# Second layer: order of the fourth tile's silu and score product around the inverse of the normalizer

**Profile.** The page is one execution under the profiler, slowest core; times in us unless marked ns, Lnnn a source line. Parts: engine busy times, 40 slices in busy tenths (PEclk is TensorE's granted clock), DMA queues, the critical chain, the costliest instruction groups (busy, mean ns, idle before and its releaser), DMA issues. The chain is left out here.

```text
span 1943.2 us, 41787 instructions
## 1 busy us (share of the span) xinstructions
PE 1794.4 (92%) x11920; PEld 1326.9 (68%) x11920; DVE 1364.1 (70%) x3338; ACT 987.9 (51%) x1887; POOL 653.2 (34%) x825
## 2 busy tenths in 40 slices
PE   3999999999999999968999869999999999999996
PEld 2565665566556665547899857777777777777775
DVE  6888888888888888747644346666666666666665
ACT  1555555555555555535444335555555555555552
POOL 2222222222222222216666533333333333333311
PEclk9999999999999999979999979999999999999998
DMA  2561122221222222205533300000000000000000
GB/s 87 151 198 55 58 65 65 65 62 61 64 65 65 65 65 65 91 1 173 184 90 90 94 28 7 12 11 11 11 11 11 11 11 11 11 11 11 11 6 11
DMA packets 106335, 105.52 MB, mean 54 GB/s; under 512 B 13576, under 2 KB 76424, under 8 KB 106024
## 3 DMA queue, kind: packets, MB, share of 16 engines
q1 hardware_dynamic: 102184, 96.44, 16.6%
q0 software_dynamic: 4096, 8.40, 1.4%
HBM read 58.58 MB, written 46.14 MB: 54 GB/s over the span
## 5 line engine op out<-in xcount | busy, mean ns | idle before, releaser
L523 ACT ACTIVATE probs<-ps_b 128x512 f32<-128x512 f32 (+1 forms) x704 | 364.1, 561 | 346.6 <-PE ps_b L336 339.2
L639 DVE TENSOR_REDUCE neg_part<-ps_a 128x4 f32<-128x512 f32 x640 | 407.6, 684 | 29.3 <-PE ps_a L315 27.7
L778 POOL TENSOR_SCALAR_AFFINE_SELECT probs<-probs 128x512 f32<-128x512 f32 x256 | 163.7, 640 | 564.0 <-ACT probs L523 564.0
L315 PE MATMUL ps_a<-k_z,q_pk 128*128 128x512 f32 x640 | 314.6, 495 | 10.5 <-DVE neg_part L639 10.5
L336 PE MATMUL ps_b<-q_max,k_z 128*128 128x512 f32 (+3 forms) x1024 | 287.3, 336 | 6.4 <-ACT probs L523 5.8
L336 PEld LDWEIGHTS ps_b<-q_max,k_z 128*128 128x128 f32 x1024 | 182.7, 189 | 72.2 <-ACT probs L523 51.3
L352 PE MATMUL ps_o<-probs,v_pk 128*32 128x512 f32 (+3 forms) x2048 | 191.8, 446 | 0.0
L315 PEld LDWEIGHTS ps_a<-k_z,q_pk 128*128 128x128 f32 x640 | 123.4, 193 | 52.1 <-DVE neg_part L639 33.8
L1517 PE MATMUL ps<-xn,phi_k 128*128 128x130 f32 x1024 | 118.5, 276 | 0.0
L1517 PEld LDWEIGHTS ps<-xn,phi_k 128*128 128x128 f32 x1024 | 116.0, 191 | 0.1
L1398 POOL TENSOR_TENSOR qn_lo<-phi_q,qn_hi 128x512 fp32r<-128x512 f32 x64 | 93.8, 1478 | 63.1 <-ACT qn_hi L1615 61.9
(11 more groups left out here) (287 smaller groups left out, 3988.5 us busy)
## 6 DMA issues: line engine op xcount, KB each, us to landing
k_z<-k_scratch SPq DMA_DIRECT2D x256, 48.0 KB
q_pk<-q_scratch SPq DMA_DIRECT2D x256, 48.0 KB
k_scratch<-kq_hi SPq DMA_DIRECT2D x32, 256.0 KB, 2.9
q_scratch<-kq_hi SPq DMA_DIRECT2D x32, 256.0 KB, 3.1
x_sorted<-zeros SPq DMA_DIRECT2D x12, 512.0 KB, 4.8
x_in<-x_sorted SPq DMA_DIRECT2D x24, 256.0 KB, 2.8
y_sorted<-y_go SPq DMA_DIRECT2D x24, 256.0 KB, 2.4
k_scratch<-kq_lo SPq DMA_DIRECT2D x16, 256.0 KB, 2.9
```

The lines of the kernel that those rows point to most:

```text
L315: pe.matmul(bank, q_pk[:, ga, s * P:(s + 1) * P], k_z[:, ga, :, kb * P:(kb + 1) * P], start=kb > s, stop=True, skip_group_check=True).then ...
L523: act.activation(probs[:, s % 2, h0:h0 + heads, 0:n], ps_b[score_bank(B_BANKS, UNITS, g, u)][:, 0:heads * n].rearrange("p (h c) -> p h c", ...
L639: dve.tensor_reduce(neg_part[:, ga % 2, s, :, kb], ps_a[score_bank(A_BANKS, BLOCKS, ga, k)][:].rearrange("p (h c) -> p h c", h=GH), AX.X, ...
L778: pool.affine_select(out=diag, in_=diag, compare_op=ALU.is_ge, fill=0.0, base=0, pattern=[[0, GH], [-1, P]], channel_multiplier=1).then_in ...
```

**Starting point.**

| what | value |
|---|---|
| median of 3 runs | 1943.6 us (1939.25 to 1946.06) |
| profiled execution, its own time | 1944.9 us |
| its span | 1943.2 us |
| PE busy | 1794.4 us (92%) |
| DVE busy | 1364.1 us (70%) |
| ACT busy | 987.9 us (51%) |
| POOL busy | 653.2 us (34%) |
| share of the chain that ended last: DVE reciprocal, L1815 | 3% |
| share of the chain: DVE score product, L1706 | 1% |
| `h` product, L1711: 80 of them, mean, idle before them | 691 ns, 76.3 us, 70.0 of it ended by the silu |

**Reference program.**

```python
# attention of layer 1: 16 heads of 64, 64 random features
phi_q = relu(einsum('bhnd,hdr->bhnr', q, RF)); phi_k = relu(einsum('bhnd,hdr->bhnr', k, RF))
kv = einsum('bhnr,bhnd->bhrd', phi_k, v)
out = einsum('bhnr,bhrd->bhnd', phi_q, kv)
normalizer = einsum('bhnr,bhr->bhn', phi_q, phi_k.sum(axis=2))[..., None] + 1e-6
out = out / normalizer                     # then @ W_out + b_out
# feed-forward of layer 1: 2 shared experts of 64 and 16 routed ones of 32 (two chosen)
out = einsum('tnm,nmd->td', silu(gs) * us, wd_s)
h = silu(einsum('td,edm->tem', flat, wg_r)) * einsum('td,edm->tem', flat, wu_r)
h = h * comb[:, :, None]                   # comb: weights of the two chosen experts, else 0
out = out + einsum('tem,emd->td', h, wd_r)
```

**Patch.** On ScalarE the silu of tile 3 comes ahead of `inv_half` instead of behind it. On VectorE the work of a tile is split into two helpers, and for tile 3 the product of silu and score comes between the reciprocal and `inv_pk`, while its product with up stays behind `inv_pk`. The other tiles, and all other engines, keep their order.

```diff
 ScalarE, body(b)
                         act.copy(kvw[:, 4 * n:4 * n + 4, :], ...).then_inc(s_kva, 1)
+                expert_tile(b, 3)
+                if exists(b):
                     wait(act, s_inv, b, 1, 1, NB)
                     wait(act, s_ipk, b, 1, 0, NB)
                     act.activation(inv_half[:], inv[:], ACT.Identity, scale=low[:, 0:1]).then_inc(s_ihalf, 1)
-                expert_tile(b, 3)
                 expert_tile(b, 4)
 VectorE
-            def experts_tile(b, i):
+            def score_tile(b, i):
+                f = b - 1
+                if exists(f):
+                    wait(dve, s_silu, f, FFN_TILES, i + 1, FFN_TILES * NB)
+                    wait(dve, s_cb, f, FFN_TILES - 1, i, (FFN_TILES - 1) * NB)
+                    dve.tensor_tensor(silu[:, i % 2, :], ps[:, ring_bank("comb", i), :], silu[:, i % 2, :],
+                                      ALU.mult).then_inc(s_hc, 1)
+
+            def hidden_tile(b, i):
                 f = b - 1
                 if not exists(f):
                     return
                 wait(dve, s_silu, f, FFN_TILES, i + 1, FFN_TILES * NB)
                 if i:
-                    wait(dve, s_cb, f, FFN_TILES - 1, i, (FFN_TILES - 1) * NB)
-                    dve.tensor_tensor(silu[:, i % 2, :], ps[:, ring_bank("comb", i), :], silu[:, i % 2, :],
-                                      ALU.mult).then_inc(s_hc, 1)
                     wait(dve, s_hc, f, FFN_TILES - 1, i, (FFN_TILES - 1) * NB)
                 wait(dve, s_up, f, FFN_TILES, i + 1, FFN_TILES * NB)
                 wait(dve, s_dn, f, 1, 0, NB)
                 dve.tensor_tensor(h[:, i, :], ps[:, ring_bank("up", i), :], silu[:, i % 2, :],
                                   ALU.mult).then_inc(s_h, 1)
+
+            def experts_tile(b, i):
+                if i:
+                    score_tile(b, i)
+                hidden_tile(b, i)
 VectorE, body(b)
                     dve.reciprocal(inv[:], norm[:]).then_inc(s_inv, 1)
+                score_tile(b, 3)
+                if exists(b):
                     wait(dve, s_ihalf, b, 1, 1, NB)
                     wait(dve, s_bc, b, 8, 0, 8 * NB)
                     dve.tensor_tensor(inv_pk[:], inv[:], inv_half[:].bitcast(F32), ALU.subtract).then_inc(s_ipk, 1)
-                experts_tile(b, 3)
+                hidden_tile(b, 3)
                 experts_tile(b, 4)
```

**Effect.** New time over old: 0.9958, so close to no change.

| | before | changed |
|---|---|---|
| median | 1944.83 us (1939.25 to 1946.99, 6 runs) | 1934.97 us (1930.95 to 1939.21, 6 runs) |
| profiled execution: span | 1943.2 us | 1933.9 us |
| DVE idle between reciprocal and packed inverse, ended by `inv_half`, all 16 turns | 13.8 us | 5.7 us |
| one turn (reciprocal to reciprocal), the turn read | 48.96 us | 48.27 us |

The ratio of the times is 0.9958, with a 95% interval of 0.9939 to 0.9976, so 8.2 us less (4.7 to 11.9 us) on 1944.83 us; the two medians differ by 9.9 us.

The account below looks back on a forecast made before the run. The prediction took VectorE's path from the reciprocal through the products to the fourth `inv` matmul's bank as the bound, not TensorE. Saving 15 x 0.7 = 10.5 us from 1943.6 us gave 1933.1 us, range 1928.5 to 1939.5.

Parts of the forecast that it names:

- VectorE's queue behind the reciprocal binds, and not TensorE: Second layer, each of 16 turns: the path runs from VectorE's reciprocal through the halves and products behind it; TensorE doesn't bind.
- the bank of TensorE's fourth `inv` matmul: End of the path in each second-layer turn: the matmul needs this bank and would go on at about 1453.25, before at 1453.95.
- the product fits into the idle time and leaves the packed inverse where it was: VectorE's 0.88 us idle after the reciprocal: first product runs from 1449.7 to 1450.4, packed inverse stays at 1450.56.
- the prediction's latest end of the silu: ScalarE, ahead of the half: the silu (0.59 us) can start by 1448.85 and end by 1449.45.
- the last product comes 0.7 us sooner: VectorE behind the packed inverse: three products remain instead of four, the last starting at about 1452.5, 0.7 us earlier.
- the second silu: ScalarE, directly behind the half: gives the last product's other input, comes 0.59 us sooner and doesn't bind.
- all 0.7 us of a turn stay: Rest of each turn: TensorE's work releases all later work, so the 0.7 us was expected to stay, 15 times: 10.5 us.
- The way to a slower kernel: ScalarE: fourth silu waits for a late gate matmul, half 1.1 us late, 0.4 us a turn lost: 1949.6 us; called unlikely.

**Why the prediction was right.**

The main cause of the 9.9 us between the medians (ratio 0.9958): in 15 turns VectorE does one product of 128x512 in the idle time between its reciprocal and the packed inverse (`inv_pk`), instead of behind the packed inverse, where its queue is the path. That makes a turn 0.69 us shorter (48.96 to 48.27 us). "The last product" below is VectorE's last of the four products of tiles 3 and 4, and "the half" is ScalarE's `inv_half`.

- **That VectorE's queue behind the reciprocal binds, and not TensorE.** Right. With one extra product-sized operation behind the packed inverse, which nothing waits for, the changed kernel's turn went from 48.27 to 48.88 us. In the kernel before, the changed one and four variants of it, with turns from 48.03 to 49.26 us, the turn was always 42.06 us longer than the time from the reciprocal's start to the start of VectorE's last product, to within 0.02 us. The prediction named the bank of TensorE's fourth `inv` matmul as what the last product frees. The profile's chain goes that way. TensorE's down matmuls, which the program puts right behind that one, wait for the same product, so the bank is one of two gates, and no run separates them.
- **That the product fits into the idle time and leaves the packed inverse where it was.** Right: the packed inverse started 4.24 us after the reciprocal's start before and after, and the idle time ahead of it fell from 0.88 to 0.34 us. The silu ended at 1446.18, 0.72 us ahead of the reciprocal's end, a wider margin than the 0.22 us that follows from the prediction's latest end of the silu.
- **That the last product comes 0.7 us sooner.** Right in kind, 0.67 us in size. The prediction took 0.7 us from the spacing of the products; the spacing is 0.60 to 0.61 us to the next independent one and 0.71 to 0.77 us to one that reads the result (in the turns read). Before, the steps from the packed inverse to the last product were 0.61, 0.71, 0.61 and 0.72 us, and with the change 0.60, 0.61 and 0.77 us: the dependent step of 0.71 us is gone, and the last step grew by 0.05 us. The growth comes with the change itself. Its helper for the second product waits for the silu once more, between the two products of each routed tile, four times a turn; the page before counts 41787 instructions and the page after 41847. Where nothing else held the second product, VectorE stood 0.03 to 0.04 us between the two in the two kernels without this wait, and 0.08 to 0.11 us in the four with it. No run takes the wait out alone, so this is read from six profiles and not tested; if it holds, the reordering without the wait would give 0.05 us a turn more, some 0.7 us in all.
- **That the earlier silu alone is worth nothing, by being off the path.** The prediction said that the second silu doesn't bind. Moving only the silu ahead of the scaled half gave a turn of 48.97 us against 48.96 us, although TensorE started up 4 0.48 us sooner (the prediction put that silu 0.59 us sooner, a size that was too large and off the path). The profile's chain before the change did run through this silu, so lying on that chain didn't show that a wait was worth removing. The earlier silu is a condition, though: moving only the product, with the silu left behind the half, made VectorE wait 1.27 us for it and the kernel slower, 1952.5 us against 1943.9 us (ratio 1.0043).
- **That all 0.7 us of a turn stay.** Right. The last product came 0.67 us sooner and the turn was 0.69 us shorter; nothing later in the turn took it over. The sum was 15 x 0.7 = 10.5 us and 1933.1 us; the median was 1934.97 us. With the turn's 0.69 us it is 15 x 0.69 = 10.4 us. Of the 1.9 us between forecast and median, 1.2 us is the starting point: the sum began at 1943.6 us, the median of three runs, and six runs gave 1944.83 us.
- **The way to a slower kernel, a late fourth silu that holds the half back,** did not come about: the silu started 0.29 us after ScalarE went idle, as soon as its gate was there, and was done before the reciprocal.

The Trainium skill, page "Perfetto Trace Analysis", section "Optimization Strategy", advises to find the gaps of the engine that one optimizes for within its regime, and the semaphore that ends each. Applied to VectorE, this trace agrees: the gap was 0.88 us, ended by `inv_half`. Applied to TensorE it led astray here: its gap of 1.02 us was ended by the silu, and moving the silu alone gained nothing (ratio 1.0014). The same page of the Trainium skill, section "Identifying the Most-Contended Engine", would start at the engine with the highest occupancy, and judges TensorE by its weight loads and not by its matmuls' busy time. In the turn read the weight loads were busy for 38.11 of 48.96 us and VectorE for 32.72, so that rule points at TensorE, while the gain was in VectorE's queue: this change gave 0.9958, and with the tile's second product moved ahead of the packed inverse too the kernel took 1929.7 us, a ratio of 0.9925 to before.

**What to carry to other kernels.**

An engine that is 70% busy can still be the path for a few microseconds of every turn; there, count the operations between the event that releases it and the last one that the next engine waits for, and move independent ones into the idle time ahead. A wait on the profile's chain can still be worth nothing: the silu's was, as VectorE's queue came to the last product later still. Such a move needs its own input early: check who computes it and whether that engine's queue has it behind the very wait that makes the gap. In a kernel with a loop, compare one turn with one turn: the turns in the middle of the layer repeated within about 0.06 us, apart from five longer ones, all with a lower granted clock, while the whole times of one kernel spread over 8 us.

**What the runs showed of the hardware.**

- On VectorE, a product of 128x512 that doesn't read the one before starts 0.59 to 0.61 us after it; one that does, and so waits for its semaphore, starts 0.71 to 0.73 us after it, or 0.77 to 0.80 us where the program has one more wait between the two. In the changed kernel these are 1448.39 to 1449.00 and 1449.00 to 1449.77. The rows' lengths (0.68 to 0.69 us) are between the two, so an independent operation overlaps the end of the one ahead, and a dependent one starts 0.1 us or more later than an independent one would. The Trainium skill, page "VectorE: DVE Perf Modes", section "The DRAIN you can't avoid", says of eight copies that they took as long with a semaphore after each as with one after the last, so that the semaphore cost nothing extra. For a dependent pair with its waits the trace differs, and the measurement decides.
- The product ahead of the packed inverse started 0.08 us before the reciprocal's recorded end (1446.82 against 1443.55 + 3.35 = 1446.90), so even the reciprocal's tail is overlapped.
- In the six profiled executions five turns were 1.0 to 1.4 us longer than their neighbours, each with a mean granted clock of 0.97, where all others behind the first turn show 1.00. With only the silu moved two turns lasted 50.40 and 50.22 us beside 48.96 us, with only the product moved 50.38 and 50.28 us beside 49.26 us, and with the extra operation one lasted 50.09 us beside 48.88 us. In each the clock was at 0.50, the lower level (1.2 GHz), for about 3 us, beginning about 7 us after the reciprocal's start. In the first of them TensorE had been busy for 2.87 us of the 4 us from 1251 us, ahead of the fall, and was busy throughout from 1256 to 1258 us, at 0.50. The same 4 us of an ordinary turn of that execution have the same 2.87 us, and its clock didn't fall, so why these five did is open. The profiled executions of the kernel before, of the changed one and of the one with both products ahead had no such turn. Two of them cost 2.7 us, over a quarter of the gain of this change.
